# A transformer tower on eight cores: the last block's mean squares from squares and a sum instead of a Gram matrix, residual scaling on ScalarE, bias by TensorE

**Profile.** How to read it: one execution, slowest core, us unless ns; L and a number is a source line. 1 busy time by engine, 2 the same in 40 slices (tenths; PEclk the granted TensorE clock), 3 DMA queues, 4 the chain that set the end, 5 groups by cost and what they waited for, 6 DMA issues and landing times.

```text
span 209.0 us, 4463 instructions; the slowest of 8 cores (207.8 to 209.0 us)
## 1 busy us (share of the span) xinstructions
PE 185.6 (89%) x1532; PEld 155.5 (74%) x1532; DVE 170.6 (82%) x501; ACT 130.2 (62%) x361; POOL 80.2 (38%) x150
## 2 busy tenths in 40 slices
PE   0265999965999999889999999989999999999994
PEld 0252454555999897358898888888999899899893
DVE  3999999899999957699999999739779766656435
ACT  4979999596899978478898888852622112101000
POOL 5889200355545525367785746311200200300200
PEclk9998799998899999999999999999999999999999
DMA  3999995300000007999999150651051532153332
GB/s 71 281 297 321 295 291 192 101 2 3 0 3 3 5 0 199 271 298 138 175 199 182 17 99 0 117 89 26 4 101 69 65 70 100 13 88 105 35 65 100
DMA packets 8166, 23.47 MB, mean 112 GB/s; under 512 B 848, under 2 KB 3792, under 8 KB 7248
## 3 DMA queue, kind: packets, MB, share of 16 engines
q0 software_dynamic: 2736, 12.51, 29.8%
q1 hardware_dynamic: 5408, 10.69, 16.7%
HBM read 21.10 MB, written 2.10 MB: 111 GB/s over the span
## 4 chain that ended last, share of the span: by engine, by line
PE 67%; DVE 17%; ACT 9%; issue 3%; POOL 1%; DMA 1%; DVEq 0%; POOLq 0%
PE psum L1445 8%; PE psum L1444 8%; PE psum L1446 8%; PE psum L1366 8%; PE psum L1373 7%; ACT kt L657 5%; PE psum L1214 3%; PE psum L1284 3%; DVE much_d L332 3%; PE psum L1297 3%; PE psum L1306 2%; PE psum L1226 2%; DVE fine_d L335 2%; PE psum L1227 2%; PE psum L1482 2%
## 5 line engine op out<-in xcount | busy, mean ns | idle before, releaser
L1444 PE MATMUL psum<-wbh,xh 128*128 128x324 f32 (+3 forms) x96 | 33.4, 348 | 0.0
L1445 PE MATMUL psum<-wbl,xh 128*128 128x324 f32 (+3 forms) x96 | 32.7, 340 | 0.0
L1446 PE MATMUL psum<-wbh,xl 128*128 128x324 f32 (+3 forms) x96 | 32.6, 340 | 0.0
L657 ACT ACTIVATE kt<-psum 64x128 f32<-64x128 f32 x62 | 24.2, 391 | 2.1 <-PE psum L1284 1.2
L480 POOL TENSOR_TENSOR much_d<-much_d 128x480 f32<-128x480 f32 x15 | 18.1, 1207 | 17.5 <-DVE fine_d L335 17.5
L1284 PE MATMUL psum<-much_d,fine_d 128*64 128x64 f32 x512 | 19.3, 231 | 4.1 <-POOL much_d L480 4.1
L1284 PEld LDWEIGHTS psum<-much_d,fine_d 128*64 128x64 f32 x512 | 17.0, 143 | 6.7 <-POOL much_d L480 5.4
L332 DVE TENSOR_TENSOR much_d<-psum,far_d 128x512 f32<-128x512 f32 (+1 forms) x32 | 19.9, 660 | 0.6 <-PE psum L1246 0.6
L1373 PE MATMUL psum<-w,hid 128*128 128x128 f32 x128 | 20.0, 288 | 0.0
L518 POOL TENSOR_TENSOR rs<-ve,powers 128x1 f32<-128x1 f32 x32 | 17.3, 551 | 6.5 <-ACT ve L679 6.4
L335 DVE TENSOR_TENSOR fine_d<-tab_d 128x448 f32<-128x448 f32 x32 | 19.4, 643 | 0.0
(11 more groups left out here) (257 smaller groups left out, 443.6 us busy)
## 6 DMA issues: line engine op xcount, KB each, us to landing
wraw<-wcat_t SPq DMA_DIRECT2D x4, 1160.0 KB, 15.2
wbl<-wcat_t POOLq DMA_DIRECT2D x8, 580.0 KB, 7.6
wbh<-wcat_t POOLq DMA_DIRECT2D x3, 1160.0 KB, 11.9
w<-w_t SPq DMA_DIRECT2D x2, 1024.0 KB, 25.7
h<-bbase_in POOLq DMA_DIRECT2D x4, 512.0 KB, 6.2
out<-h SPq DMA_DIRECT2D x6, 162.0 KB, 3.3
out<-h SPq DMA_DIRECT2D x4, 188.0 KB, 2.7
winm<-win_t SPq DMA_DIRECT2D x1, 512.0 KB, 6.9
```

The costliest lines, as they stand in the source:

```text
L657: ins = a(dst, src, ACT.Copy)
L1444: mm(dst, xh[:, u, k, :], wbh[:, k, o:o + n], start=(k == 0), stop=False)
L1445: mm(dst, xh[:, u, k, :], wbl[:, k, o:o + n], start=False, stop=False)
L1446: return mm(dst, xl[:, u, k, :], wbh[:, k, o:o + n], start=False, stop=(bank == 4 and k == A - 1))
```

**Timings so far.**

| what | value |
|---|---|
| time, median of 3 runs | 210.46 us (210.3 to 210.99) |
| the profiled execution: its own time, its span | 210.82 us, 209.0 us |
| spans of the 8 cores | 207.8 to 209.0 us |
| TensorE busy | 185.6 us (89%) |
| VectorE busy | 170.6 us (82%) |
| ScalarE busy | 130.2 us (62%) |
| GpSimd busy | 80.2 us (38%) |
| granted TensorE clock, 72 to 132 us | 1.00 |

**Reference program.**

```python
h = _L0_tok_ref(L0_tok_log_dt, x, L0_tok_B, L0_tok_inv_A_real, L0_tok_A_imag, 1024)   # K
h = h + _L0_attn_ref(_layernorm(h, axis=-1), L0_attn_Win, L0_attn_bin, ...)
h = h + _L0_ffn_ref(_layernorm(h, axis=-1), L0_ffn_W_base, ...)

def _layernorm(x, axis=-1, eps=1e-05):
    m = jnp.mean(x, axis=axis, keepdims=True)
    v = jnp.var(x, axis=axis, keepdims=True)
    return (x - m) / jnp.sqrt(v + eps)

# inside _L0_attn_ref
h = jnp.einsum('blv,dv->bld', x, Win) + bin
```

**Change tried.** The Gram matrix of the last block is gone. ScalarE squares the block, VectorE sums the squares over the 8 chunks, and one product with a column of 1/L gives the mean squares. Residuals are scaled without the bias, three by ScalarE and one by VectorE; TensorE lays the bias into each sequence's bank ahead of the placements, which accumulate on it. VectorE's order is changed, ScalarE's copy of the second weight chunk and its negation move behind the scalings, and for the first normalisation of the tower VectorE adds epsilon instead of ScalarE. `squares` and `reduced` lie in `h1`, which is free then.

```diff
-GRAMS = ((7, 0), (7, 128), (7, 256), (1, 0))
+GRAMS = ((7, 0), (7, 128), (7, 256))
+SQUARED = (1, 0)
...
     if t < 3:
-        return ((), ((2, 0, 4),), ((3, 0, 4),))[t]
+        return ((t + 1, 0, 4),)
...
+        squares = h1[:, 2].rearrange("p (a n) -> p a n", a=A)
+        reduced = h1[:, 3, 0:C * BLOCK]
...
+            act.wait_ge(s_evd, 1)
+            act.wait_ge(s_ev, BATCHES)
+            a(squares, kt[:, NB - 1], ACT.Square).then_inc(s_squares, 1)
+
+            def block_residual(b, centres, roots):
+
+                act.wait_ge(s_cen, centres)
+                act.wait_ge(s_krs, roots)
+                a(res[:, b], res[:, b], ACT.Copy, scale=rsk[:, 3, b:b + 1]).then_inc(s_res, 1)
+
 
             act.wait_ge(s_wcat[0], 16)
-            act.wait_ge(s_evd, 1)
-            for k in range(2):
-                nc.scalar.copy(wbh[:, k], wraw[:, k]).then_inc(w_hi[0], 1)
-                negate(k, 0, 4)
+            nc.scalar.copy(wbh[:, 0], wraw[:, 0]).then_inc(w_hi[0], 1)
+            negate(0, 0, 4)
+            block_residual(0, 1, 1)
+            block_residual(NB - 1, 2, 2)
+            block_residual(2, 4, 1)
+            nc.scalar.copy(wbh[:, 1], wraw[:, 1]).then_inc(w_hi[0], 1)
+
             def slot(t, stage):
                 for n, w in normed(stage):
+                    if n == 0 and w == 0:
+                        continue
...
-            def block_variances(i):
-
-                b = STATISTICS[i]
-                n = b.stop - b.start
-
-                dve.wait_ge(s_stat, b.stop)
-                for j in range(b.start, b.stop):
+            def first_variances():
+
+                n = NB - 1
+
+                dve.wait_ge(s_stat, n)
+                for j in range(n):
                     bank, at = GRAMS[j]
                     ins = v.tensor_tensor_reduce(diagonal[:, j], psum[:, bank, at:at + C * BLOCK], ident[:], 1.0 / L, 0.0,
                                                  ALU.mult, ALU.add, rsk[:, 4, j:j + 1])
                 ins.then_inc(s_gram, 1)
-                if n == 1:
-                    dve.wait_ge(s_gram, i + 1)
-                    ts(rsk[:, 1, b], rsk[:, 4, b], EPS, None, ALU.add).then_inc(s_m2, 1)
-                dve.wait_ge(s_proj, b.stop)
-                bank, at = PROJECTED[b.start]
-                if n == 1:
-
-                    mean = psum[:, bank, at + D:at + D + 1]
-                    dve.wait_ge(s_m2, 2)
-                    stt(rsk[:, 2, b], mean, mean, rsk[:, 1, b], ALU.mult, ALU.subtract, reverse1=True).then_inc(s_kve, 1)
-                    ts(rsk[:, 0, b], mean, 1.0, None, ALU.mult).then_inc(s_cm, 1)
-                    dve.wait_ge(s_cm, i + 1)
-                    centred(b.start)
-                    return
-                ts(rsk[:, 0, b], psum[:, bank, at + D:at + D + (n - 1) * (D + 1) + 1:D + 1], 1.0, None,
+                dve.wait_ge(s_proj, n)
+                bank, at = PROJECTED[0]
+                ts(rsk[:, 0, 0:n], psum[:, bank, at + D:at + D + (n - 1) * (D + 1) + 1:D + 1], 1.0, None,
                    ALU.mult).then_inc(s_cm, 1)
-                dve.wait_ge(s_cm, i + 1)
-                tt(rsk[:, 1, b], rsk[:, 0, b], rsk[:, 0, b], ALU.mult).then_inc(s_m2, 1)
-                dve.wait_ge(s_m2, i + 1)
-                dve.wait_ge(s_gram, i + 1)
-                stt(rsk[:, 2, b], rsk[:, 4, b], EPS, rsk[:, 1, b], ALU.add, ALU.subtract).then_inc(s_kve, 1)
-                for j in range(b.start, b.stop):
-                    centred(j)
-
-            def block_residual(b):
-
-                dve.wait_ge(s_cen, b + 1)
-                stt(res[:, b, :], res[:, b, :], rsk[:, 3, b:b + 1], binb[:], ALU.mult, ALU.add).then_inc(s_res, 1)
+                dve.wait_ge(s_cm, 1)
+                tt(rsk[:, 1, 0:n], rsk[:, 0, 0:n], rsk[:, 0, 0:n], ALU.mult).then_inc(s_m2, 1)
+                dve.wait_ge(s_m2, 1)
+                dve.wait_ge(s_gram, 1)
+                stt(rsk[:, 2, 0:n], rsk[:, 4, 0:n], EPS, rsk[:, 1, 0:n], ALU.add, ALU.subtract).then_inc(s_kve, 1)
+
+            def last_variance():
+
+                b = NB - 1
+                bank, at = PROJECTED[b]
+                mean = psum[:, bank, at + D:at + D + 1]
+                dve.wait_ge(s_proj, NB)
+                ts(rsk[:, 0, b:b + 1], mean, 1.0, None, ALU.mult).then_inc(s_cm, 1)
+                dve.wait_ge(s_stat, NB)
+                bank, at = SQUARED
+                ts(rsk[:, 1, b:b + 1], psum[:, bank, at:at + 1], EPS, None, ALU.add).then_inc(s_m2, 1)
+                dve.wait_ge(s_m2, 2)
+                stt(rsk[:, 2, b:b + 1], mean, mean, rsk[:, 1, b:b + 1], ALU.mult, ALU.subtract,
+                    reverse1=True).then_inc(s_kve, 1)
+                dve.wait_ge(s_cm, 2)
...
-            dve.wait_ge(s_bin, 16)
-            block_variances(0)
+            first_variances()
+            dve.wait_ge(s_squares, 1)
+            v.tensor_reduce(reduced, squares.rearrange("p a n -> p n a"), AXIS.X, ALU.add).then_inc(s_reduced, 1)
+            centred(0)
+            last_variance()
+            for b in (NB - 1, 1, 2):
+                centred(b)
             dve.wait_ge(s_krs, 1)
-            for b in range(NB - 1):
-                block_residual(b)
-            block_variances(1)
-            dve.wait_ge(s_krs, 2)
-            block_residual(NB - 1)
+            dve.wait_ge(s_cen, 3)
+            ts(res[:, 1], res[:, 1], rsk[:, 3, 1:2], None, ALU.mult).then_inc(s_res, 1)
...
+                if k == 0 and w == 0:
+                    dve.wait_ge(t_mv[0], 1)
+                    ts(ve[:, 0, 0:1], mv[:, 0, 0, 1:2], EPS, None, ALU.add).then_inc(t_ve[0], 1)
...
-            gram(NB - 1, range(A))
             project(NB - 1, range(A))
-
-            def placed(c, blocks):
-
-                for b in blocks:
+            bank, at = SQUARED
+            pe.wait_ge(s_reduced, 1)
+            mm(psum[:, bank, at:at + 1], reduced, over_l[:, 0:1], start=True, stop=True).then_inc(s_stat, 1)
+
+            def placed(c):
+
+
+                mm(psum[:, STREAM[c], 0:D], ident[:, 0:1].broadcast_to([P, H]), binb[:], start=True, stop=False,
+                   skip_group_check=True)
+                if c == 0:
+                    pe.wait_ge(s_res, NB)
+                for b in range(NB):
                     ins = mm(psum[b * BLOCK:(b + 1) * BLOCK, STREAM[c], 0:D], ident[:, c * BLOCK:(c + 1) * BLOCK],
-                             res[:, b], start=True, stop=(b == NB - 1), skip_group_check=True)
-                if NB - 1 in blocks:
-                    ins.then_inc(s_placed, 1)
+                             res[:, b], start=False, stop=(b == NB - 1), skip_group_check=True)
+                ins.then_inc(s_placed, 1)
 
             late_means(LATE_PLACED)
-            pe.wait_ge(s_kve, 1)
-            pe.wait_ge(s_res, NB - 1)
-            placed(0, range(NB - 1))
-            pe.wait_ge(s_res, NB)
-            placed(0, [NB - 1])
-            for c in range(1, C):
-                placed(c, range(NB))
+
+            pe.wait_ge(s_cen, NB)
+            pe.wait_ge(s_kve, 2)
+            pe.wait_ge(s_bin, 16)
+            for c in range(C):
+                placed(c)
```

More of the change, by code:

```diff
@@ L14 @@
 ACT = mybir.ActivationFunctionType
+AXIS = mybir.AxisListType
 CORES = 8
@@ L278, in build_program @@
             sem("g_" + n) for n in ("dq", "dvm", "dvl", "kp", "ev", "evd", "plain", "none"))
-        s_wmean, s_wneg, s_gram, s_proj, s_stat, s_cen, s_cm, s_m2, s_kve, s_krs, s_res, s_placed = (
-            sem("p_" + n) for n in ("wmean", "wneg", "gram", "proj", "stat", "cen", "cm", "m2", "ve", "rs", "res", "placed"))
+        s_wmean, s_wneg, s_gram, s_proj, s_stat, s_cen, s_cm, s_m2, s_kve, s_krs, s_res, s_placed, s_squares, s_reduced = (
+            sem("p_" + n) for n in ("wmean", "wneg", "gram", "proj", "stat", "cen", "cm", "m2", "ve", "rs", "res", "placed", "squares", "reduced"))
         s_tab, s_tanh, s_scaled = sem("t_tab"), sem("t_tanh"), sem("t_scaled")
```

**Effect.** The kernel now needs 1.4% more time.

| kernel | time, median (range) | ratio to before |
|---|---|---|
| before | 210.73 us (210.3 to 211.16) | |
| changed | 214.31 us (212.36 to 214.75, 4 executions) | 1.014, 95% interval 1.0075 to 1.0205 |
| changed, measured again beside a run of before | 214.31 us (214.18 to 214.51, 4 executions) | 1.0169, 1.015 to 1.0187 |

The change makes the kernel slower by about 3.5 us at the medians. The page of the changed kernel, to set beside the table of before: the span is 3.4 us longer and TensorE busy 3.2 us longer, though it has fewer instructions.

What follows compares the result with a forecast made beforehand. TensorE was taken to set the pace between kernel construction and tower, with the last block's variance, power, scaling and placement following in series. Sum: 210.46 minus about 0.16 gives 210.3 us, range 209.6 to 211.1.

Steps and rivals of the forecast that it cites:

- The bias products: On TensorE ahead of the column means: three products of 0.2 us each, delaying the means from 84.23 to about 84.7.
- The power near 81.7 instead of 82.23: Last block's variance before the tower: sum ends near 80.75, then 0.4 us one-column product and 0.55 us small steps.
- 1.23 us for the sum: VectorE's sum over 1,024 elements: like another full pass of that size, 1.23 us, ending near 80.75.
- The way to the slower side: VectorE sums over a stride of 128 elements at half speed: 1.2 us more, kernel 211.4 us; chance of slower 0.18.
- From the power to the first statistics: Between power near 81.7 and first statistics near 83.65: centrings, one scaling, and eight passes after the first placement, not two.
- three centrings: After the power, on the path to the first statistics: three of 0.28 us each, ending near 82.5.
- one scaling of 0.35 us: After the centrings, before the first placement: ScalarE still scales one block, 0.35 us.
- VectorE adding the first epsilon: After the first statistics, in the tower's first normalisation: saves some 0.15 us more.
- The first transpose comes only 0.1 to 0.2 us earlier: Tower's first transpose on TensorE, behind the column means, before at 85.74: 0.1 to 0.2 us earlier, shifting the tower.
- Column means at 84.7 us: TensorE's column means ahead of the first transpose: delayed by three bias products from 84.23 to about 84.7.

**Why the prediction was wrong.**

It forecast 210.3 us, 0.16 us under before, with at most 211.1 us. The kernel took 214.31 us, 3.5 us over the kernel before (210.77 and 210.81 us in the runs beside the experiments). The main cause is on TensorE, in two parts, about 1.95 us and 1.0 us:

- **The half clock, about 1.95 us, was missing from the prediction altogether.** Without the Gram matrix TensorE has nothing to do from the end of the last projection to the sum of squares. On core 3 of the traced execution it was busy for 1.53 us of the 3 us from 79 to 82 us, and its granted clock then fell to 0.50 (1.2 GHz) until about 89 us; the tower's first transpose came 2.74 us later than on cores at full clock. Eight products of no use in TensorE's waits, which raise that busy time to 2.86 us, kept all cores of the trace at 1.00 and brought the kernel from 214.31 to 212.36 us. With the Gram matrix back the clock stayed full as well (212.75 us), and the one execution of the changed kernel in which no core stood out took 212.36 us too. By the spans the loss hits one or two of eight cores in most executions (once four, once none), which is enough, as the slowest core is the time. Why one core falls and its neighbour with the same program does not, is left open: core 5 was busy for 1.48 us in the same 3 us and kept its clock.
- **The bias products, 1.0 us, were mis-sized.** The prediction put them at 0.2 us each, 0.6 us for three. Each cost 0.56 us: four placements take 2.68 us with three bias products between them and 1.01 us without. In the chain of waits of a core at full clock a product has 0.42 us, and a placement 0.36 us where it had 0.25 in an unbroken run; that full-width products end the overlap of the 32-column placements is argued from this, not shown. Column means and the first transpose stand behind them in TensorE's order. The bias by TensorE alone, in the kernel before, took 211.75 us against 210.77. There, counted from the last product of the kernel construction, the column means came 1.6 us later and the first transpose 1.05 us later, as before it had waited for its input and not for TensorE.

The two parts overlap, and the split holds for the order in which they are taken here. With the bias products alone out of the changed kernel (and the bias left out with them) it took 211.65 us, 2.66 us less, although three cores of its trace were at the half clock: that clock cost the first transpose 0.85 to 1.23 us there.

The rest, 0.6 us, is the difference between the kernel with the products of no use and the kernel before with only the bias moved (212.36 and 211.75 us). It is the longer way to the tower's first statistics. Up to the power the two differ by 0.04 us (4.05 and 4.01 us from VectorE's first variance instruction). Behind the power it is 1.96 us for 1.45, mostly as two scalings on ScalarE, 0.70 us together, stand there in place of one of 0.29 us on VectorE. Point by point:

- "The power near 81.7 instead of 82.23", 0.5 us earlier, failed: counted from the last product of the kernel construction it came 0.02 us later (6.30 and 6.28 us). The prediction took 1.23 us for the sum from an instruction that reads side by side; the sum reads over a stride of 128 elements and took 1.94 us. VectorE began it 0.2 us sooner than forecast, which gave a part back. The way to the slower side that the prediction named was this one, at 1.2 us; the stride was the reason (1.22 us without it) and cost 0.72 us. Its 211.4 us lies above the stated range, and 210.3 plus 1.2 would be 211.5. Laying the squares for the sum made ScalarE's square 2.08 us long instead of 1.06, and the kernel stayed at 214.36 us. The Trainium skill, page "SBUF — State Buffer", section "Door 1: The DMA port swizzle", says that SBUF has lines of 16 bytes and that each access that crosses to a new line pays; 4 fp32 values share one. The two traces agree that a stride past such a line costs whichever side has it, 0.72 us in reading and 1.02 us in writing; no run has a stride inside a line, so its length is not shown here.
- From the power to the first statistics the prediction had 1.95 us, and 1.96 us were measured (before 1.51). The number held, its parts did not, which is luck. It put three centrings (0.84 us) and one scaling of 0.35 us on the path. The centrings ran beside GpSimd's power and ended at 81.96 us on core 5; ScalarE waited for the power and then ran two scalings, 0.70 us, to 82.63 us.
- VectorE adding the first epsilon was to save 0.15 us and saved 0.05: from the first statistics to the start of the normalisation it takes 1.48 us, where before it took 1.53.
- "The first transpose comes only 0.1 to 0.2 us earlier" was the step at which the sum broke: at full clock it came 1.55 us later. It did not follow from the prediction's own figures either. Column means at 84.7 us that take 1.12 us end at 85.82 us, behind the 85.74 us at which the transpose started before.

On the clock the Trainium skill, page "TensorE: Matmul & The Clock Gate", section "What's actually happening", says that a monitor sets the clock by how busy TensorE has been recently. The traces agree. Four traces are of kernels that have the gap: the changed kernel twice, without its bias products, and with the squares laid for the sum. Of their 32 cores, busy for 1.39 to 1.78 us between 79 and 82 us, 7 were at 0.50 afterwards. Of the 32 cores in the four traces without the gap (before, the bias alone moved, the Gram matrix back, the products of no use) none was. Among the 32 with the gap the busy time does not sort them: the 7 had 1.39 to 1.68 us, the others 1.40 to 1.78.

**What to carry to other kernels.**

Before taking work from an engine whose clock follows its load, look at what fills the gap: here getting the mean squares by squares and a sum brought the tower's first transpose 0.24 us forward against the Gram matrix and left the kernel 1.6 us slower. On an engine with a fixed order, price a small product by what it interrupts and by what stands behind it, not by its passes: a bias product of two passes among packed placements cost 0.56 us each time, ahead of the tower's first step. And look at each core's span and clock in the result, as one core at the half clock is the whole kernel's time.

**What the runs showed of the hardware.**

- ScalarE's square of 128x1024 f32 takes 1.06 us written side by side and 2.08 us written 8 elements apart; VectorE's sum over 8 takes 1.22 us read side by side and 1.94 us over a stride of 128 elements.
- The half clock does not cost the same everywhere: the first transpose was 2.74 us late with the bias products in TensorE's order, and 0.85 to 1.23 us without them.
- A core's loss is not the kernel's: the struck core's span was 2.7 us over that of a core that reached this stretch at the same time (212.4 and 209.7 us), and 2.0 us over the longest of the others (210.4 us).
